# Layer 1's attentions: 32x32 block turns on VectorE and a values product on 4 by 2 array tiles

### What does this kernel compute?

```python
q = q.reshape(B, N, HEADS, DIM_HEAD).transpose(0, 2, 1, 3) * SCALE     # B 4, N 256, HEADS 16, DIM_HEAD 64
sim = jnp.einsum('bhid,bjd->bhij', q, k)
sim = jnp.where(causal, neg, sim)                                      # first attention only
attn = jax.nn.softmax(sim, axis=-1)
out = jnp.einsum('bhij,bjd->bhid', attn, v)
out = out.transpose(0, 2, 1, 3).reshape(B, N, INNER)
return out @ W_attn_out + ...
```

### What does the change do?

The probabilities are no longer divided before the values product. VectorE turns them in 32x32 blocks, so that within a row strip of 32 the key runs on the partitions, and the values are laid out four times over by DMA to match. The product of a window (128 queries, all 16 heads) uses four row strips and two column tiles, with one PSUM bank for each row strip. The inverse row sums are spread by GpSimd, turned by TensorE and copied by ScalarE, and VectorE multiplies the product by them. The output projection and the residual are done for each window of 128 queries.

```diff
+        def wide_widen(pe, A, w):
+            until(pe, A.spread, w + 1)
+            if w:
+                until(pe, A.normed, w)
+            ...
+            for c in range(8):
+                last = nc.tensor.transpose(ps[:, 6 + c // 4, tile(c % 4)], inverse_spread[:, tile(c)], ident[:, :])
+            last.then_inc(A.widened.sem, 1)
+
+        def wide_weigh(pe, A, w, part):
+            blocks = A.keys(4 * w) // BLOCK
+            if part == 0:
+                until(pe, A.turned, 4 * w + 4)
+                until(pe, A.widened_sb, w + 1)
+                ...
+            turned = A.turned_out(w).rearrange("p (c h k) -> p c h k", c=8, h=2)
+            for j in range(blocks // 2 * part, blocks // 2 * part + blocks // 2):
+                for i in range(BLOCKS):
+                    for p in range(2):
+                        r = slice(BLOCK * i, BLOCK * i + BLOCK)
+                        last = nc.tensor.matmul(ps[DH * p:DH * p + DH, 4 + i, 0:S], v_rep[r, 8 * (w // 2) + j, :],
+                                                turned[r, :, p, BLOCK * j:BLOCK * j + BLOCK], start=(j == 0), stop=(j == blocks - 1),
+                                                skip_group_check=True)
+
+        def wide_out(pe, A, w):
+            until(pe, A.normed, w + 1)
+            ...
+            for c in range(8):
+                at = A.base + 9 * P + DH + P * c
+                last = nc.tensor.matmul(ps[:, 5, 0:P], w1[:, at:at + P], outs[:, w // 2 % 2, c, tile(w % 2)], start=(c == 0), stop=(c == 7))
+
+        def wide_pe(pe, A):
+            ...
+            for n in range(WIDE_UNITS + 7):
+                if n + 1 < WIDE_UNITS:
+                    wide_score(pe, A, n + 1)
+                for c in chunks_at(n):
+                    wide_project(pe, A, c)
+                if n % 4 == 1 and 5 <= n < WIDE_UNITS + 5:
+                    wide_widen(pe, A, (n - 5) // 4)
+                if n % 4 == 2 and n >= 10:
+                    wide_out(pe, A, (n - 10) // 4)
+                if n % 4 == 3 and n >= 7:
+                    wide_weigh(pe, A, (n - 7) // 4, 0)
+                if n % 4 == 0 and n >= 8:
+                    wide_weigh(pe, A, (n - 8) // 4, 1)
+
+        def wide_act(act, A):
+            ...
+            for n in range(WIDE_UNITS + 3):
+                if n < WIDE_UNITS:
+                    exps(n)
+                for c in chunks_at(n):
+                    stage(c)
+                if n % 4 == 2 and n >= 6:
+                    w = (n - 6) // 4
+                    until(act, A.widened, w + 1)
+                    ...
+                    for i in range(2):
+                        ins = nc.scalar.copy(wide_inverse[:, half(i)], ps[:, 6 + i, :])
+
+        def wide_dve(v, A, add):
+            ...
+            def turn(u):
+                ...
+                nc.vector.transpose(A.turned_out(w)[:, n * (u % 4):n * (u % 4) + n], A.probs(u)).then_inc(A.turned.sem, 1)
+
+            def normalise(w):
+                until(v, A.weighed, w + 1)
+                until(v, A.widened_sb, w + 1)
+                ...
+                nc.vector.tensor_tensor(outs[...], ps[:, 4:8, 0:S]..., wide_inverse..., ALU.mult).then_inc(A.normed.sem, 1)
+            ...
+            for n in range(WIDE_UNITS + 7):
+                if n % 4 == 1 and n >= 9:
+                    normalise((n - 9) // 4)
+                if n + 1 < WIDE_UNITS:
+                    maxima(n + 1)
+                if n % 4 == 0 and 4 <= n < WIDE_UNITS + 4:
+                    ...
+                    nc.vector.reciprocal(rsum[:, w % 4, :], sums[:, w % 4, :]).then_inc(A.inverted.sem, 1)
+                if 1 <= n <= WIDE_UNITS:
+                    turn(n - 1)
+                if n % 4 == 2 and n >= 10:
+                    ...
+                    add(w)
+
+        def wide_pool(pool, A):
+            for w in range(WINDOWS):
+                ...
+                nc.gpsimd.tensor_copy(inverse_spread.rearrange("p (h d) -> p h d", h=H),
+                                      rsum[:, w % 4, :].unsqueeze(2).broadcast_to([P, H, DH])).then_inc(A.spread.sem, 1)
+
+        def wide_sp(sp, A):
+            sp.wait_ge(A.v_sems[1], 1)
+            rows = v_rep.rearrange("p (t j) n -> p t j n", j=BLOCKS)
+            for i in range(BLOCKS):
+                for j in range(BLOCKS):
+                    sp.dma_start(rows[BLOCK * i:BLOCK * i + BLOCK, :, j, :], v_all[BLOCK * j:BLOCK * j + BLOCK, :, 0:DH]).then_inc(A.v_sems[3], 16)
```

More of the change, by code:

```diff
@@ L392, in norm_act @@
                 warm(act, following)
+        X_PARTS = (2, 2, NT, 1, 1, 1, 1, 1)
         def x_before(k):
-            return sum(2 if j < 3 else 1 for j in range(k))
+            return sum(X_PARTS[:k])
         def x_ready(k):
@@ L404, in wait @@
                 else:
-                    eng.wait_ge(x_done, x_before(k - 1) + i + 1)
+                    chunks_ = 2 if k <= 3 else 1
+                    eng.wait_ge(x_done, x_before(k - 1) + (i + 1) * X_PARTS[k - 1] // chunks_)
             return wait
@@ L1235, in q_chunk @@
             return (sq, xc)[c // 2][:, half(c % 2)].rearrange("p (s q) -> p s q", s=2)
[L1237 to L1253, removed]
-                until(act, A.projected, n + 1)
[L1255 to L1328, removed]
-        y1 = sem("L1_y")
+        WIDE_UNITS, WINDOWS, BLOCK = UNITS * B, 2 * B, 32
+        BLOCKS = P // BLOCK
+        prob_flat = [x.rearrange("p j k -> p (j k)") for x in prob3]
+        turned_bufs = [arena[:, E1 * FF1 + 4 * N:E1 * FF1 + 8 * N], mA[:, 0:4 * N]]
+        outs = arena[:, E1 * FF1:E1 * FF1 + 4 * N].rearrange("p (b c q) -> p b c q", b=2, c=8)
@@ new lines, in build, with __init__, counted, keys @@
+        v_rep = mA[:, 4 * N:6 * N].rearrange("p (j n) -> p j n", n=DH)
+        inverse_spread = probT[:, 0, :, :].rearrange("p c n -> p (c n)")
+        wide_inverse = probT[:, 1, :, :].rearrange("p c n -> p (c n)")
+        class Wide:
+            def __init__(self, causal, base, v_sems, norm, added):
+                self.causal, self.base, self.v_sems, self.norm, self.added = causal, base, v_sems, norm, added
+                def counted(what, name, n):
+                    c = Counted(attn_sems[name], attn_totals.get(name, 0))
+                    attn_totals[name] = c.past + n
+                    return c
+                self.scored, self.maxed, self.exped, self.turned = (
+                    counted(x, y, WIDE_UNITS) for x, y in (("scored", "scored"), ("maxed", "maxed"), ("exped", "exped"),
+                                                           ("turned", "turned0")))
+                self.inverted, self.spread, self.widened, self.widened_sb, self.weighed, self.normed, self.outed = (
+                    counted(x, y, WINDOWS) for x, y in (("inverted", "inverted"), ("spread", "pool_normed"), ("widened", "moved0"),
+                                                        ("widened_sb", "moved1"), ("weighed", "weighed"), ("normed", "normed"),
+                                                        ("outed", "outed")))
+                self.projected, self.staged = (counted(x, x, 4 * B) for x in ("projected", "staged"))
+            def keys(self, u):
+                return P if self.causal and u // 4 % 2 == 0 else S
+            def probs(self, u):
+                return prob_flat[u % 3][:, 0:4 * self.keys(u)]
+            def turned_out(self, w):
+                n = self.keys(4 * w)
+                return turned_bufs[w % 2][:, 0:H * n]
@@ new lines, in chunk_bank, with chunks_at, staged_by, wide_project @@
+        def chunk_bank(n):
+            return 4 + n % 4 if n < 8 else 5 - n % 2
+        def chunks_at(n):
+            if n in (0, 1, 3):
+                return {0: (2, 3), 1: (4, 5), 3: (6, 7)}[n]
+            c = 8 + (n - 9) // 4 * 2
+            return (c, c + 1) if n >= 9 and n % 4 == 1 and c < 4 * B else ()
+        def staged_by(w):
+            return min(8 + 2 * w, 4 * B)
+        def wide_project(pe, A, n):
+            if 4 <= n < 8:
+                until(pe, A.staged, n - 3)
+            if n >= 8:
+                until(pe, A.normed, (n - 8) // 2 + 1)
+            b, c = n // 4, n % 4
+            for s in range(2):
+                at = A.base + P * (2 * c + s)
+                mm = nc.tensor.matmul(ps[:, chunk_bank(n), S * s:S * s + S], w1[:, at:at + P], hT[:, S * b:S * b + S], start=True, stop=True)
+            mm.then_inc(A.projected.sem, 1)
@@ new lines, in wide_score @@
+        def wide_score(pe, A, u):
+            b, qt, nk = u // UNITS, u // 4 % 2, A.keys(u)
+            until(pe, A.staged, 4 * b + u % 4 + 1)
+            if u >= 2:
+                until(pe, A.exped, u - 1)
+            banks = [ps[:, 2 * (u % 2) + p, :].rearrange("p (s k) -> p s k", s=2) for p in range(2)]
+            for s in range(2):
+                for p in range(2):
+                    r = slice(DH * p, DH * p + DH)
```

(141 more changed lines are left out.)

### What did one profiled run look like?

How to read it: one execution, slowest core, us unless ns; L and a number is a source line. 1 busy time by engine, 2 the same in 40 slices (tenths; PEclk the granted TensorE clock), 3 DMA queues, 4 the chain that set the end, 5 groups by cost and what they waited for, 6 DMA issues and landing times.

```text
span 803.7 us, 15388 instructions; the slowest of 8 cores (795.9 to 803.7 us)
## 1 busy us (share of the span) xinstructions
PE 689.7 (86%) x6186; PEld 437.6 (54%) x6186; DVE 463.4 (58%) x1006; ACT 327.9 (41%) x1004; POOL 117.3 (15%) x153
## 2 busy tenths in 40 slices
PE   5489889999999999999999999799675699756848
PEld 2146555334455565466666656498422645544636
DVE  2688635445348888756999996524453234401653
ACT  2146553213246666525676663222323232401351
POOL 1411100000022222211232231000420011100110
PEclk9779997999999999999999999799755555955888
DMA  6699215002000000000000000500500400400000
GB/s 176 162 204 268 78 52 159 1 0 88 1 1 1 1 2 2 1 1 0 1 2 1 1 1 1 210 1 1 181 0 27 121 1 1 159 4 2 1 1 4
DMA packets 27462, 38.57 MB, mean 48 GB/s; under 512 B 5632, under 2 KB 24832, under 8 KB 26496
## 3 DMA queue, kind: packets, MB, share of 16 engines
q1 hardware_dynamic: 27392, 37.60, 15.8%
HBM read 32.28 MB, written 5.31 MB: 47 GB/s over the span
## 4 chain that ended last, share of the span: by engine, by line
PE 79%; DVE 8%; issue 5%; ACT 4%; DMA 3%; SPq 0%; POOL 0%; DVEq 0%; ACTq 0%
PE ps L455 9%; PE ps L1311 8%; PE ps L476 7%; PE ps L1117 4%; PE ps L1118 4%; PE ps L1129 4%; PE ps L1286 3%; PE ps L1247 3%; PE ps L1831 3%; PE ps L770 2%; PE ps L1863 2%; PE ps L329 2%; PE ps L1500 2%; PE ps L305 2%; PE ps L1315 2%
## 5 line engine op out<-in xcount | busy, mean ns | idle before, releaser
L515 DVE TENSOR_REDUCE negmax<-ps 128x4 f32<-128x1024 f32 (+1 forms) x76 | 83.6, 1101 | 42.5 <-PE ps L1832 23.8
L559 ACT ACTIVATE prob<-ps,negmax 128x256 f32<-128x256 f32 (+1 forms) x212 | 93.3, 458 | 33.4 <-DVE negmax L515 26.8
L545 POOL TENSOR_SCALAR prob<-prob,rsum 128x256 f32<-128x256 f32 (+1 forms) x53 | 53.2, 1004 | 300.6 <-DVE rsum L519 300.6
L508 DVE COPY probT<-ps 128x512 f32<-128x512 f32 x116 | 75.1, 681 | 19.0 <-PE ps L455 18.2
L476 PE MATMUL ps<-probT,v_all 128*64 128x256 f32 x448 | 62.5, 392 | 3.9 <-issue 3.5
L525 DVE TENSOR_SCALAR prob<-prob,rsum 128x256 f32<-128x256 f32 (+1 forms) x159 | 63.4, 453 | 1.9
L455 PE MATMUL ps<-consts,prob 128*128 128x128 f32 x380 | 55.6, 289 | 0.0
L1156 DVE TENSOR_TENSOR prob<-prob,ps 128x512 f32<-128x512 f32 (+1 forms) x36 | 22.6, 628 | 55.1 <-ACT prob L1146 55.0
L455 PEld LDWEIGHTS ps<-consts,prob 128*128 128x128 f32 x380 | 42.8, 146 | 18.7 <-issue 16.1
L1146 ACT ACTIVATE prob<-ps 128x512 f32<-128x512 f32 (+1 forms) x36 | 19.8, 550 | 76.0 <-PE ps L1081 52.0
L827 DVE TENSOR_REDUCE km<-ps 128x2 f32<-128x512 f32 x64 | 41.2, 685 | 11.7 <-PE ps L730 10.3
(11 more groups left out here) (340 smaller groups left out, 1232.1 us busy)
## 6 DMA issues: line engine op xcount, KB each, us to landing
arena<-in_e SPq DMA_DIRECT2D x2, 4096.0 KB, 15.3
arena<-qkscratch SPq DMA_DIRECT2D x16, 256.0 KB, 5.3
qkscratch<-arena SPq DMA_DIRECT2D x16, 192.0 KB, 4.2
mA<-in_m SPq DMA_DIRECT2D x1, 3072.0 KB, 11.1
w<-in_w SPq DMA_DIRECT2D x1, 2240.0 KB, 18.5
w<-in_relv SPq DMA_DIRECT2D x1, 2048.0 KB, 8.9
mA<-in_m SPq DMA_DIRECT2D x1, 1920.0 KB, 11.2
qkscratch<-arena SPq DMA_DIRECT2D x8, 128.0 KB, 5.2
```

Of the source, the lines that this page charges most:

```text
L508: copy(A.probT(u, c), ps[:, 4 + c, :]).then_inc(A.moved[c].sem, 1)
L515: nc.vector.tensor_reduce(negmax[:, u % 2, :], s, X, ALU.max, negate=True).then_inc(A.maxed.sem, 1)
L545: last = nc.gpsimd.tensor_scalar(rows, rows, rsum[:, u % 4, j:j + 1], None, ALU.mult)
L559: last = nc.scalar.activation(prob3[u % 3][:, j, 0:n], s, ACT.Exp, bias=negmax[:, u % 2, j:j + 1], accum_out=sums[:, u % 4, j:j + 1])
```

### How fast was the old version?

| | |
|---|---|
| time, median of 3 runs | 806.0 us (802.63 to 816.91) |
| profiled execution: its own time, its span | 805.51 us, 803.7 us |
| TensorE / VectorE / ScalarE / GpSimd busy | 689.7 / 463.4 / 327.9 / 117.3 us |
| causal attention, from its first score | about 234 us |
| cross-attention, until its last output matmul | about 505 us |

### Did it help?

Faster: a run takes 3.3% less time than it did.

| | before | after |
|---|---|---|
| time, median | 805.78 us (802.63 to 816.91) | 780.37 us (776.48 to 791.85) |
| ratio to before | | 0.9673, 95% interval 0.9622 to 0.9724 |
| span of the profiled execution | 803.7 us | 779.0 us |
| TensorE / VectorE busy | 689.7 / 463.4 us | 650.9 / 402.5 us |
| causal attention, first score to the next norm's first matmul | 128.2 us | 118.1 us |

The ratio is one of undisturbed runs: the changed kernel's run of 791.85 us, in which two cores were granted a clearly lower clock than the rest, is not among them. The two attentions lost 27.0 us, the whole kernel 25.4 us. On other cores both stretches have the same length to 0.1 us. The norm between them takes 8.6 us on some cores and 10.3 us on others, in both kernels, and is no part of the gain.

The account below looks back on a forecast made before the run. The prediction took TensorE and VectorE together to bound both attentions. From 806 us, 44 us of turns go and 14 us of waits come back, giving 776 us, range 750 to 803; VectorE's relief only makes room.

Parts of the forecast that it names:

- 14 us given back: Both attentions: TensorE waits once a window for ScalarE's widened inverse and VectorE's product, 1 us on each of 16 windows.
- 320 fewer turns, 44 us: TensorE in both attentions: 448 turns of 0.137 us become 128, taking 44 us off.
- The values product with four times the passes costs the same, as 8 tiles run at once: TensorE's values product: 448 passes become 1,792, on 8 tiles instead of 2, and still take 61 us.
- The row that the step leaned on: Layer 0's 16 passes on four column tiles start within 0.3 us, taken to show that tiles with two passes each overlap.
- VectorE from 4.2 to 2.8 us a unit: VectorE, per four heads with 256 keys: copies and scalings go; block transpose, quarter product and short add come.
- Both engines must get lighter: Both attentions: VectorE and TensorE both sit on the path that sets the end, so cutting one is not enough.
- The way to the other side, four tiles at once and not eight: Values product takes 122 us instead of 61, kernel ends at 837 us; slower by over 2% was given 0.12.

### Why was the prediction right, and where it missed?

The prediction was 776 us, from 44 us less TensorE work and 14 us given back; measured were 780.4 us against 805.8.

The main cause is TensorE's work. In the two attentions its busy time fell from 254.2 to 210.0 us at an unchanged granted clock of 1.00. With turns of the same number put back into the changed kernel it took 808.1 us, ratio 1.0017 (0.9991 to 1.0042) to before: nothing of the gain was left. VectorE's relief is its condition in the cross-attention: in the kernel before, with three of four turns left out, the two attentions lost 14.5 us, and with most of VectorE's scaling left out as well 31.1 us; the 16.6 us between lie all in the cross-attention.

- **320 fewer turns, 44 us.** Right in size. The 44.2 us measured are the fall of all TensorE work together: taken as groups, which overlap and so do not add up to it, the turns fell by 46.0 us (62.8 to 16.8) and the values product by 7.0 (62.5 to 55.5).
- **The values product with four times the passes costs the same, as 8 tiles run at once.** Right, and a little better: 64 passes took 1.98 us, 0.031 each, so a window's 128 took 3.96 us where four units had taken 4.3. The row that the step leaned on showed passes on column tiles alone; that four row strips overlap too was first seen here. The Trainium skill, "TensorE: Matmul & The Clock Gate", Part 3 (packing small matmuls), says that tiles of different rows and columns run together, one starting some 4 ns behind the other. The trace agrees that they run together: a pass lasts 0.380 us from start to end, and they come 0.031 us apart. An estimate from the page's 4 ns and from a pass's 0.233 us on the full array (16 passes in 3.72 us) is (233 + 7 x 4) / 8 = 33 ns, near the 31 measured.
- **VectorE from 4.2 to 2.8 us a unit.** The way is right, the size too large. In the cross-attention VectorE was busy for 119.9/32 = 3.75 us a unit before and 86.8/32 = 2.71 after, 1.0 less and not 1.4: the sum added mean durations of instructions that overlap at their ends (56 copies of 0.676 us took 35.7 us, 0.64 each). The new parts were sized right: the block transpose of 1,024 f32 elements took 1.22 us (estimate 1.2), the product 1.20 us. The Trainium skill, "Vector Engine (DVE) Microarchitecture Reference", section 3.8 (the reshape front-end), gives this transpose one element per cycle and lane; the trace agrees in that it takes as long as a maximum over as many elements, 1.22 us.
- **"Both engines must get lighter".** This step failed for the causal attention. There TensorE was busy for 90.0 of 90 us in mid-stream and VectorE for 75.8, 84%, which already pointed to TensorE alone. With only a quarter of the turns, and VectorE's work untouched, the causal attention fell from 128.2 to 116.4 us; with VectorE's scaling taken out instead it stayed at 128.2; with both it was 116.4. In the cross-attention the step held: the same cuts gave 2.6, 3.0 and together 19.2 us of 132.6.
- **14 us given back, 1 us in each of 16 windows, in waits for VectorE's product and ScalarE's widened inverse.** The size was near, the parts were not. TensorE's idle time rose by 17.2 us, from 6.6 to 23.8. Of these 23.8 us, 12.9 are waits for VectorE's product, as forecast, and none is put down to the widened inverse. Another 2.8 are for VectorE's residual add, and 8.3 lie at the heads of the two streams, in waits for exponentials and copied queries, where 2.2 lay before; the forecast had both at nothing. In mid-stream the windows cost 7.1 us in all, 0.7 to 0.9 in each of nine; the ends of the streams cost 8.4. That parts which were left out make up for windows which cost less is luck. This term, 3 us too small, is most of the 4 us by which the prediction was low.
- **The way to the other side, four tiles at once and not eight,** did not come: it put the product at 122 us, and it took 55.5.

After the change TensorE still bounds, but loosely. Taking seven of eight widening turns away, 11.9 us of its work, shortened the attentions by 9.0 us; the 320 turns put back lengthened them by 30.2. And a second maximum a unit on VectorE, which nearly restored its old load, cost 12.7 us in the causal attention and 28.6 in the other, though VectorE had been idle for 47 and 29 us there. It delays the product that TensorE waits for, and the granted clock fell: on a core that kept 1.00 the causal attention took only 9.6 us more, and of the 28.6 us in the cross-attention, at 0.91, 16.0 are more idle time of TensorE and 12.6 longer busy time for the same work.

### What carries over to other kernels?

Where two engines are both over 95% busy in a stage, expect little from cutting one until the other is cut too: here the gains were 2.6 and 3.0 us alone and 19.2 together. Where one was at 100% and the other at 84%, only cutting the first shortened the stage. That holds for taking work away; work added to an engine that idles can still lengthen the stage if it stands ahead of something the busy engine waits for. Small matmuls with a quarter of the rows were four times as many at no cost here, sent out in turn over eight tiles; other orders were not tried. Waits that a change adds are to be looked for at the head and the end of a stream, not only in its windows.

### What did the runs show of the hardware?

- f32 passes of 32 rows, 64 columns and 256 moving elements, on eight tiles in turn: 64 in 1.98 us, 31 ns each; with two tiles of 128 rows, 0.136 us each.
- A block transpose of 128x1024 f32 from SBUF to SBUF: 1.22 us on VectorE, the same as its maximum from PSUM.
- In the kernel after, with waits of up to 1.6 us, TensorE kept its granted clock of 1.00 at 88% busy in the cross-attention. With a second maximum a unit on VectorE it waited for up to 3.7 us at a time. There, after 18.5 busy us of 25 and a wait of 1.89, eight passes took 3.40 us instead of 1.99, nearly the ratio of the clock's two levels, 1.2 and 2.4 GHz, and the granted clock was 0.66 from 425 to 430 us. A wait does not decide it alone: after another of 1.89 us the eight passes took 1.99, and with the same waits in the causal attention, 2.29 us the longest, its granted clock was 1.00 on core 5 and 0.97 on core 6.

```profile
400.00:425.00 25.00, 18.54 (x273) 13.70 (x271) 22.68 (x24) 13.64 (x52) 2.08 (x2) 0.93 0.01 2
425.00:430.00 5.00, 5.00 (x20) 4.05 (x22) 3.34 (x3) 2.15 (x7) 0.00 (x0) 0.66 0.01 3
```
